# Joint rows return by two transfers a round, and the finishing stage takes over work ahead of the scan

## The edit

The joint rows of a round go to a DRAM buffer by one store and come back into X by one load; the loads of rounds 2 and 3 are issued in attention's block, and tiles 0, 5, 10 and 15 of attention wait for the round that they need. The rounds have PSUM banks and moments of their own, and VectorE takes and normalises them in a new order. The attention weights are loaded in the first stage, and their products with a1 and a2 are made in the joint-group stage. The near coefficients (near_adj, near_inverse) are made in attention's block, multiplied on GpSimd. The finishing stage transposes X where it lies, shares the normalisation between ScalarE (6 graphs of 8) and GpSimd (2 of 8), and the copies into x_fm between ScalarE and VectorE. It also loads the scan's constants, coefficients and inverse degrees, cuts the edges of the first span and multiplies the between blocks. The scan's buffers take the place of hn, x_in and norm_t lie in x_fm, and in the first span six of the eight gate chunks come after the base products.

```diff
+def store_fused(sp, dram, x_in, f, returned):
+    q = FUSE_ORDER[f]
+    found = whole_chunks(q)
+    low, high = whole_graphs(q)
+    sp.dma_start(dram["joints_back"][low:high].rearrange("(c b) n d -> (b n) c d", c=len(found)),
+                 x_in[0:rows_of(found[0][1]), q * PER_QUAD:q * PER_QUAD + len(found), :]).then_inc(returned[f], 16)
+def take_fused(sp, dram, X, f, returned, joined):
+    low, high = whole_graphs(FUSE_ORDER[f])
+    sp.wait_ge(returned[f], 16)
+    sp.dma_start(X[0:JOINTS, low:high, :], dram["joints_back"][low:high].rearrange("b n d -> n b d")).then_inc(joined[f], 16)
...
+                if it == 1:
+                    for name, source in (("w_att", "L2_W"), ("w_att_t", "L2_W_t"), ("a1", "L2_a1"), ("a2", "L2_a2"),
+                                         ("gamma", "L2_gamma"), ("beta", "L2_beta")):
+                        sp.dma_start(attend[name][:], dram[source]).then_inc(attend["in"], 16)
...
             sp.wait_ge(last_normed, 1)
-            for f, q in enumerate(FUSE_ORDER):
-                sp.wait_ge(normed, f + 1)
-                for k, (_, start, count) in whole_chunks(q):
-                    for b in range(count):
-                        sp.dma_start(X[0:JOINTS, start + b, :], x_in[b * JOINTS:(b + 1) * JOINTS, q * PER_QUAD + k, :]
-                                     ).then_inc(joined, 16)
+            sp.wait_ge(normed, 1)
+            store_fused(sp, dram, x_in, 0, returned)
+            sp.wait_ge(normed, 2)
+            store_fused(sp, dram, x_in, 1, returned)
+            take_fused(sp, dram, X, 0, returned, joined)
+            sp.wait_ge(normed, 3)
+            store_fused(sp, dram, x_in, 2, returned)
+            take_fused(sp, dram, X, 1, returned, joined)
+            sp.wait_ge(normed, 4)
+            store_fused(sp, dram, x_in, 3, returned)
             sp.wait_ge(inverse_stored, 32)
-            sp.wait_ge(joined, 16 * B)
...
+                if i == 3:
+                    act.wait_ge(wa_done, 1)
+                    nc.scalar.copy(attend["wa1"][:], ps[:, INVERSE, P:2 * P])
+                    nc.scalar.copy(attend["wa2"][:], ps[:, INVERSE, 2 * P:3 * P]).then_inc(wa_ready, 1)
...
-                in_order(i - 10, normalise)
                 in_order(i - 8, fuse)
-                in_order(i - 9, take)
+                if i == 9:
+                    take(0)
+                if i == 11:
+                    take(1)
+                    normalise(0)
+                    take(2)
+                    normalise(1)
+                    take(3)
+                    normalise(2)
+                    normalise(3)
...
                     nc.tensor.transpose(ps[0:B, INVERSE, 0:P], node_degree[:], identity[:]).then_inc(inverse_turned, 1)
+                if i == 2:
+                    pe.wait_ge(attend["in"], 16 * 6)
+                    pe.wait_ge(inverse_step, 5)
+                    nc.tensor.matmul(ps[:, INVERSE, P:2 * P], attend["w_att_t"][:], attend["a1"][:], start=True, stop=True)
+                    nc.tensor.matmul(ps[:, INVERSE, 2 * P:3 * P], attend["w_att_t"][:], attend["a2"][:], start=True,
...
         block = ctx.enter_context(nc.Block())
+        @block.sync
+        def _(sp):
+            take_fused(sp, dram, X, 2, returned, joined)
+            take_fused(sp, dram, X, 3, returned, joined)
+            sp.wait_ge(near_cleared, 1)
+            for m in range(P // S):
+                part, width = slice(m * S, (m + 1) * S), min(REACH, P - m * S)
+                sp.dma_start(near_adj[part, :, 0:width], dram["adj_nm"][part, :, m * S:m * S + width]).then_inc(near_in, 16)
+                sp.dma_start(near_inverse[part, 0:width].rearrange("p q b -> p (q b)"),
+                             dram["inverse_n"][m * S:m * S + width].rearrange("q b -> (q b)").unsqueeze(0)
+                             .broadcast_to([S, width * B])).then_inc(near_in, 16)
+            sp.wait_ge(near_ready, 1)
+            sp.dma_start(near_coefs, near_inverse[:]).then_inc(near_out, 16)
+            sp.wait_ge(near_out, 16)
...
             for i in range(ITERATIONS):
                 in_turn(i, (0, bar), (4, invert), (2, widen))
+                if i == TILES:
+                    pool.wait_ge(near_in, 16 * 2 * (P // S))
+                    nc.gpsimd.tensor_tensor(near_inverse[:], near_inverse[:], near_adj[:].rearrange("p b q -> p q b"),
+                                            ALU.mult).then_inc(near_ready, 1)
         @block.vector
         def _(dve):
...
                         in1=beta[:], op0=ALU.mult, op1=ALU.add)
                 one.then_inc(hn_ready, 1)
-            dve.wait_ge(w_in, 96)
...
         @block.tensor
...
-            pe.wait_ge(w_in, 96)
-            nc.tensor.matmul(ps[:, 0, 0:P], w_t[:], a1[:], start=True, stop=True)
-            nc.tensor.matmul(ps[:, 0, P:2 * P], w_t[:], a2[:], start=True, stop=True).then_inc(wa_done, 1)
-            pe.wait_ge(wa_ready, 1)
...
+                for f, q in enumerate(FUSE_ORDER):
+                    if t == (whole_graphs(q)[0] + TILE - 1) // TILE:
+                        pe.wait_ge(joined[f], 16)
                 if t >= SLOTS:
...
+            for n in range(S):
+                sp.dma_start(ahead["inverse_group"][n * GB:(n + 1) * GB],
+                             inverse_t.rearrange("(b g) i -> b g i", g=NG)).then_inc(between_in, 16)
+            sp.dma_start(ahead["between"][:], dram["adj_between"]).then_inc(between_in, 16)
+            def keep_part(c):
+                sp.wait_ge(normed, c + 1)
+                sp.wait_ge(normed_pool, c + 1)
+                part = slice(c * PART, (c + 1) * PART)
+                sp.dma_start(x_kept[:, part, :], X[:, part, :]).then_inc(kept, 16)
+            load_inverse(sp, dram, ahead["inverse_fm"], 0, ahead["inverse_in"])
+            for name, source in (("wx", "L3_wx"), ("wh", "L3_wh"), ("bias_x", "L3_bx"), ("bias_h", "L3_bh"),
+                                 ("same_graph", "same_graph")):
+                sp.dma_start(ahead[name][:], dram[source]).then_inc(ahead["constants_in"], 16)
+            load_coefs(sp, near_coefs, ahead["coefs"], 0, ahead["coefs_in"])
+            load_coefs(sp, near_coefs, ahead["coefs"], 1, ahead["coefs_in"])
+            for c in range(PARTS_OF):
+                keep_part(c)
+            sp.wait_ge(ahead["constants_in"], 16 * 5)
...
+            def bend(c):
+                part = hn[:, c * PART:(c + 1) * PART, :]
+                nc.scalar.activation(part, part, ACT.Gelu).then_inc(gelu_ready, 1)
+            def normalise(c):
+                act.wait_ge(shift_ready, c + 1)
+                for b in range(ON_POOL, PART):
+                    part = X[:, c * PART + b, :]
+                    one = nc.scalar.activation(part, part, ACT.Identity, bias=shift[:, c, b:b + 1], scale=rstd[:, c, b:b + 1])
+                one.then_inc(normed, 1)
+            def lay(c):
+                act.wait_ge(turned, 2 * c + 1)
+                nc.scalar.copy(x_fm[:, :, c * PART:c * PART + 4], ps[:, 2 * (c % 4), :].rearrange(
+                    "p (b n) -> p n b", b=4)).then_inc(laid_act, 1)
+            for i in range(ITERATIONS):
+                in_turn(i, (0, bend), (2, normalise), (3, lay))
...
+            def normalise(c):
+                pool.wait_ge(shift_ready, c + 1)
+                for b in range(ON_POOL):
+                    part = X[:, c * PART + b, :]
+                    one = nc.gpsimd.tensor_scalar(part, part, rstd[:, c, b:b + 1], shift[:, c, b:b + 1], ALU.mult, ALU.add)
+                one.then_inc(normed_pool, 1)
+            for i in range(ITERATIONS):
+                in_turn(i, (0, scale), (0, normalise))
+                if 2 <= i < 2 + S:
+                    cut_edges(nc, ahead["adj_span"], adj, keep, 0, i - 2, ahead["span_cut"])
+                if i == 5:
+                    pool.wait_ge(between_in, 16 * (S + 1))
+                if 5 <= i < 5 + SPAN // S - 1:
+                    target = i - 4
+                    columns = ahead["inverse_group"][:].rearrange("p g (m i) -> p m g i", i=SPAN)[:, :, :, target * S:(target + 1) * S]
+                    for pair, (_, to) in enumerate(BLOCK_PAIRS):
+                        if to == target:
+                            part = ahead["between"][:, :, pair]
+                            nc.gpsimd.tensor_tensor(part, part, columns, ALU.mult).then_inc(ahead["between_ready"], 1)
...
+            def measure(c):
+                part = X[:, c * PART:(c + 1) * PART, :]
+                dve.wait_ge(gelu_ready, c + 1)
+                nc.vector.tensor_tensor(part, part, hn[:, c * PART:(c + 1) * PART, :], ALU.add).then_inc(added, 1)
+                dve.wait_ge(added, c + 1)
+                for b in range(PART):
...
+                nc.vector.tensor_scalar(shift[:, c], mv[:, c, :, 0], -1.0, None, ALU.mult).then_inc(negated, 1)
+            def lay(c):
+                dve.wait_ge(turned, 2 * c + 2)
```

(117 more changed lines are left out.)

228 lines of the change are left out of this document (69 added, 159 removed).

## What the kernel has to compute

```python
x = _layernorm(x + L0(x, adj, ...), axis=-1)        # gated graph convolution, 5 layers
x = _layernorm(x + L1(x, adj, ...), axis=-1)        # 5 groups of joints; changes only 25 joints
x = _layernorm(x + L2(x, adj, W, a, gamma, beta))   # attention
x = _layernorm(x + L3(x, adj, ...), axis=-1)        # scan over the nodes

# L2
Wh = jnp.matmul(h, W)
s1 = jnp.einsum('bnf,f->bn', Wh, a1); s2 = jnp.einsum('bnf,f->bn', Wh, a2)
e = s1[:, :, None] + s2[:, None, :]
e = jnp.where(e > 0, e, ALPHA * e)
e = jnp.where(adj > 0, e, NEG)
h_prime = jnp.matmul(jax.nn.softmax(e, axis=2), Wh)
...
return jax.nn.gelu(hn, approximate=False)

# L3: norm_adjT = swapaxes(adj, 1, 2) * dinv[:, :, None], with dinv = 1 / sum(adj)
def step(h, i):
    x_par = jnp.einsum('bj,bjd->bd', norm_adjT[:, i], h)
    iou = x @ W_ioux.T + b_ioux + x_par @ W_iouh.T + b_iouh
    r, z = sigmoid(iou split in two)
    hc = jnp.tanh(x @ W_coux.T + b_coux + x_par * r @ W_couh.T + b_couh)
    h_new = z * x_par + (1.0 - z) * hc
```

## Baseline

| | |
|---|---|
| time before | 1248.81 us, median of 3 runs (1246.35 to 1250.6) |
| profiled execution, its own time | 1253.64 us |
| its span | 1251.8 us |
| busy PE, DVE, ACT, POOL | 80%, 69%, 39%, 43% of the span |
| chain that ended last | PE 20%, DVE 6%, ACT 3%, DMA 2%, issue 2%, POOL 1% |
| finishing stage | ScalarE's first GELU starts at 751.49 us, its last copy into x_fm at 799.40 us (1.07 us) |
| VectorE in it | one part of 8 graphs starts every 3.60 us (758.29, 761.89, 765.49) |
| first transfer of the finishing stage | issued at 749.48 us |
| first piece of the scan's block in the chain | 801.77 us |

### Its profile

The page is one execution under the profiler, slowest core; times in us unless marked ns, Lnnn a source line. Parts: engine busy times, 40 slices in busy tenths (PEclk is TensorE's granted clock), DMA queues, the critical chain, the costliest instruction groups (busy, mean ns, idle before and its releaser), DMA issues. The chain is left out here.

```text
span 1251.8 us, 22143 instructions
## 1 busy us (share of the span) xinstructions
PE 996.1 (80%) x7285; PEld 668.0 (53%) x7285; DVE 859.2 (69%) x2850; ACT 490.2 (39%) x1142; POOL 541.0 (43%) x803
## 2 busy tenths in 40 slices
PE   8999999999999999959019951559868857966792
PEld 4666565656656656647017741436545645645561
DVE  3576877777777777754207989067777777777776
ACT  3444444444444444423007757523313322331331
POOL 2333444443435343410115645335736654573552
PEclk9999999999999999979559975665665666576655
DMA  4020201111111111000000005733543333544331
GB/s 156 1 72 10 66 22 45 34 35 52 35 47 37 45 43 25 11 20 1 16 24 1 1 1 151 260 106 98 119 130 80 93 78 118 118 108 131 65 72 45
DMA packets 74359, 80.43 MB, mean 64 GB/s; under 512 B 31108, under 2 KB 51332, under 8 KB 73732
## 3 DMA queue, kind: packets, MB, share of 16 engines
q1 hardware_dynamic: 72084, 78.06, 23.1%
q10 hardware_dynamic: 2160, 0.96, 0.3%
HBM read 59.22 MB, written 10.56 MB: 56 GB/s over the span
## 5 line engine op out<-in xcount | busy, mean ns | idle before, releaser
L400 POOL TENSOR_TENSOR zh<-z,h 128x512 f32<-128x512 f32 x64 | 96.8, 1513 | 218.3 <-ACT z L335 218.3
L1859 PE MATMUL ps<-x_near,wh 128*32 128x64 f32 x2048 | 76.9, 293 | 63.3 <-DVE x_near L1744 59.9
L539 DVE TENSOR_TENSOR n<-n,z 128x512 f32<-128x512 f32 x80 | 71.7, 896 | 51.2 <-ACT n L345 50.9
L529 DVE SCALAR_TENSOR_TENSOR n_pre<-ps,b_hh,r 128x512 f32<-128x512 f32 x80 | 59.6, 745 | 65.3 <-ACT r L333 65.3
L333 ACT ACTIVATE r<-ps,b_rz 128x512 f32<-128x512 f32 x80 | 55.0, 687 | 118.4 <-PE ps L675 118.4
L1859 PEld LDWEIGHTS ps<-x_near,wh 128*32 128x32 f32 x2048 | 48.6, 147 | 92.2 <-DVE x_near L1744 85.0
L1645 ACT ACTIVATE ps<-ps,bias 128x64 f32<-128x64 f32 x128 | 37.1, 290 | 152.5 <-PE ps L1859 152.3
L1708 POOL TENSOR_TENSOR sums<-sums,far 128x256 f32<-128x256 f32 (+7 forms) x116 | 88.0, 758 | 14.7 <-DVE sums L1802 14.7
L335 ACT ACTIVATE z<-ps,b_rz 128x512 f32<-128x512 f32 x80 | 55.0, 687 | 82.2 <-PE ps L679 82.2
L1692 POOL TENSOR_TENSOR x_near<-x_near,coefs 128x64 f32<-128x64 f32 x124 | 43.8, 353 | 95.1 <-DVE x_near L1744 54.6
L675 PE MATMUL ps<-agg_sb,w_both 128*128 128x512 f32 x160 | 83.0, 600 | 0.0
(11 more groups left out here) (219 smaller groups left out, 2426.1 us busy)
## 6 DMA issues: line engine op xcount, KB each, us to landing
coefs<-near_coefs SPq DMA_DIRECT2D x16, 320.0 KB, 6.9
coefs<-near_coefs SPq DMA_DIRECT2D x16, 288.0 KB, 7.1
h_in<-in_x_fm SPq DMA_DIRECT2D x16, 256.0 KB, 3.9
x_rows<-in_x_nm SPq DMA_DIRECT2D x16, 256.0 KB, 4.0
adj<-in_adj_nm SPq DMA_DIRECT2D x16, 256.0 KB, 3.1
X<-in_x_nm SPq DMA_DIRECT2D x8, 512.0 KB, 4.4
staged<-X SPq DMA_DIRECT2D x8, 512.0 KB, 3.2
x_kept_scratch<-X SPq DMA_DIRECT2D x8, 512.0 KB, 4.4
```

The costliest lines, as they stand in the source:

```text
L400: nc.gpsimd.tensor_tensor(zh[:, s, :], z[:, s, :], src[:, s, :], ALU.mult).then_inc(zh_ready, 1)
L529: nc.vector.scalar_tensor_tensor(out=n_pre[:, s, :], in0=ps[:, HN[s], :], scalar=b_hh[:, 2:3], in1=r[:, s, :], op0=ALU.add, op1=ALU.mult). ...
L539: nc.vector.tensor_tensor(n[:, s, :], n[:, s, :], z1[:, s, :], ALU.mult).then_inc(n_scaled, 1)
L1859: one = nc.tensor.matmul(ps[rows, bank, column], wh[:, which, rows], moving, start=False, stop=True, skip_group_check=True)
```

## On the chip

The edit saved 4.7% of the run time.

The changed kernel takes 1191.18 us (median of 4 runs, 1189.9 to 1192.97) against 1249.7 us for the kernel before in the same runs (4 runs, 1246.35 to 1253.48). The ratio is 0.9532, with a 95% interval from 0.95 to 0.9564, so it is 58.5 us faster. The profiled execution has a span of 1191.0 us for 1251.8.

What follows compares the result with a forecast made beforehand. The prediction took issuing and staging waits, more than TensorE, to bound the changed stretch, with the scan latency-bound. 36 + 6 + 10 - 2 = 50 us off 1248.8 gave 1199; it predicted 1198 us, range 1184 to 1212.

Steps and rivals of the forecast that it cites:

- The finishing stage: Between attention and the scan: 43 us against 49 with VectorE setting the pace, so 6 us saved.
- The main cause: End of the joint-group stage: without SyncE's 64 small transfers the stage ends near 611, not 644, saving about 33 us.
- Attention's weights: Start of attention: weights and their product come from inside the joint-group stage, saving 3 to 4 us more.
- the front of attention: Joint-group stage's end and attention's start: the joint rows' return and the weights together, counted as 36 us saved.
- a tail of 8: End of the finishing stage: scale, normalise, transpose and copy add about 8 us after VectorE's 35 us for eight parts.
- The scan's head: Edge cut to first gate matmul: 23.6 us fall to about 13 with transfers and cuts made ahead; 10 us counted.
- The 2 us counted against it: Attention: GpSimd's two clears before its first mask bars and its coefficient product in the tail cost about 2 us.
- The rival: Scan: lost clock or crowding transfers lengthen steps some 13%, 55 us over 426, ending at 1254 us; slower given 0.02.

## Review

### Why the prediction was right, and which terms were off

**The main cause: 37.9 of the 60.8 us between the spans, predicted 33.** In the kernel before, SyncE issued 64 transfers of joint rows for 46.5 us and the joint-group stage waited for all of them. VectorE's last normalisation ended at 609.19, and from then until the next stage began at 645.7 no engine computed. With this one part put back into the changed kernel it took 1229.8 us, a ratio of 0.9814 for 0.9532, and attention's first transpose moved from 607.8 to 645.7. The prediction named this wait and gave it 33 us, from 644 to 611. Both ends were a little off. The old stage ended at 645.7, since the last transfer had to land too. The new one ended near 607.5: VectorE's new order ended its last normalisation at 604.75 for 609.19, and SyncE issued the last store at 606.73. The new order was not run alone; with 64 transfers it can't have counted, since SyncE issued them over the same 46.5 us, from 597.4 on, with it as without it. With 64 transfers awaited by tile TensorE started at 613.3; with one store and one load a round, all awaited at the end, at 616.1. So awaiting by tile alone, or fewer transfers alone, gets most of it.

**Attention's weights: 6.0 us, predicted 3 to 4.** The kernel before waited at the start of attention for six loads, then for two products and two copies. With the 64 transfers put back and the weights still ahead, the first transpose started at 645.7 for 651.7. Together the front of attention gained 43.9 us where the prediction had 36: this sum is the term that was mis-sized, by 8 us.

**The finishing stage: 6 us predicted, 5.8 measured, for a reason in part wrong.** The prediction took 49 us for the stage before, from a first GELU at 751.5, but that GELU started at 749.6. The prediction let VectorE set the pace, with 35 us for eight parts and a tail of 8. VectorE took 33.0 us (706.45 to 739.41), but GpSimd, with a power of 1.64 us a part, its share of the normalisation, the cuts and the products in one queue, ran 4.6 to 5.3 us a part from the second on and had fallen 4.1 us behind: it took up the last part's moments at 743.52. So the tail to VectorE's last copy (750.93) was 11.5 us. Errors of opposite sign left the size right, which is luck. With the cuts and products taken out of the stage it took 40.6 us for 45.3, VectorE set the pace, and the tail was 7.5 us, close to the 8 that the prediction allowed. With the staging copy put back, behind the loads for the scan in SyncE's queue, the stage took 51.6 us, about the 51.1 of the kernel before; a copy issued ahead of those loads was not run, so how much the copy alone costs stays open. The shared normalisation and the shared copies into x_fm were not put back alone either.

**The scan's head: 10 us predicted, 12.3 measured over the same stretch.** From the start of its block to the first gate it takes 11.3 us (751.21 to 762.53) for 23.6, where 13 were forecast. The prediction gave those 13 only as one sum, so which piece of it was too large can't be told. Counted from ScalarE's last copy into x_fm, as in the table of starts, the head takes 13.15 us for 25.96, which is 12.8 saved. With only the computing put back the head, so counted, took 17.6 us; with the loads too, and only the new order of the gate chunks kept, 26.1. So the loads ahead are worth 8.4 us net. The computing ahead gave 4.5 us at the head and took 4.7 from the finishing stage.

**The 2 us counted against it** for GpSimd's clears and its coefficient product in attention did not come: attention took 96.2 us for 96.6. The product did stop VectorE for 1.2 us, as the last section shows, in a stretch that did not lengthen. The clears (0.69 and 0.70 us, from 607.79) stand beside attention's first matmuls; VectorE's first sum with a mask starts at 613.19, right as TensorE's products for it end (611.47 plus 1.69).

**The rival**, a scan 13% longer from a lower clock or crowding transfers, did not occur. The scan took 428.5 us for 426.4. That it gave back 2 us in this execution is no more than it varies among these kernels (425.1 to 429.9).

The sum was 50 us against 58.5 timed and 60.8 between the spans; 1198 us was forecast for 1191.2 measured, inside the range. Most of the difference is the front of attention, 43.9 us for 36.

### What to carry to other kernels

When a stage ends with many small transfers, look at who needs them first: letting the next stage start and wait by tile gave 32.4 of 37.9 us, and fewer transfers gave 29.6; only many transfers together with a wait for all of them cost the whole. An issue queue works in order, so look also at what stands ahead of a copy that the stage waits for. Loads that a later stage waits for are worth moving ahead. Computing moved ahead is only worth it on an engine that has room in that stage, so price it against the queue of the engine that sets the stage's pace.

### What the runs showed of the hardware

GpSimd and some operations of VectorE stop each other for the length of an instruction. In the kernel after, VectorE's tiny 128x4 operation behind attention's maximum, which reads two inputs from SBUF, takes 0.16 us elsewhere, and 1.36 us beside GpSimd's coefficient product, ending when that ends:

```profile
689.04 2.02 POOL L1256 TENSOR_TENSOR near_inverse<-near_inverse,near_adj 128x704 f32<-128x704 f32 x1
689.72 1.36 DVE L1288 SCALAR_TENSOR_TENSOR lower<-top 128x4 f32<-128x4 f32 x1
```

In the other direction GpSimd's normalisation of two graphs takes 0.89 us with VectorE idle (at 741.17), and 1.92 us beside VectorE's sum of 1.21 us:

```profile
717.40 1.92 POOL L1454 TENSOR_SCALAR X<-X,rstd,shift 128x128 f32<-128x128 f32 x2
...
717.78 1.21 DVE L1476 TENSOR_TENSOR X<-X,hn 128x1024 f32<-128x1024 f32 x1
```

Not every VectorE operation does this: beside its BATCH_NORM_STATS2, from 731.89 to 733.54, the same normalisation took 0.88 us (at 732.02).

The Trainium skill, SBUF — State Buffer, section "SBUF: two separate sides", calls the port pair that the two share an exclusive lock that the first one holds for its whole instruction, and counts VectorE operations with two SBUF inputs among those that take it. Both pairs of rows agree with it, and so does the row beside the statistics, which read X alone.

The step chain of the scan is the same in all eight kernels here, yet its profiled length went from 425.1 us (64 transfers awaited by tile) to 429.9 (staging put back). TensorE's granted clock goes with it. In shares of full speed over the whole scan it was 0.61 in the four executions from 425.1 to 426.4 us, 0.59 in the three from 427.6 to 429.5, and 0.58 in the one of 429.9. Two of these windows are the kernel after and the changed kernel with only the computing ahead put back (stretch, length, busy PE, PEld, DVE, ACT, POOL with counts, granted clock, DMA share, GB/s):

```profile
762.53:1191.00 428.47, 318.97 (x4127) 227.54 (x4126) 323.38 (x1381) 118.28 (x423) 231.92 (x463) 0.59 0.37 92
...
761.69:1186.90 425.21, 311.07 (x4127) 221.32 (x4126) 322.15 (x1381) 118.00 (x423) 232.42 (x463) 0.61 0.37 92
```

What moves the clock between its levels of 1.2 and 2.4 GHz here was not tried. It sets a floor of some 2.4 us each way under comparisons of profiled spans, so differences between two kernels were read from the stages ahead of the scan and from the timed ratios.
